# The order of the recurrence's and the cell's tanh on ScalarE in a fused attention, RNN, LSTM and expert kernel

**Trace summary.** How to read it: one execution, slowest core, us unless ns; L and a number is a source line. 1 busy time by engine, 2 the same in 40 slices (tenths; PEclk the granted TensorE clock), 3 DMA queues, 4 the chain that set the end, 5 groups by cost and what they waited for, 6 DMA issues and landing times.

```text
span 616.8 us, 15682 instructions
## 1 busy us (share of the span) xinstructions
PE 522.3 (85%) x5315; PEld 404.9 (66%) x5315; DVE 331.1 (54%) x1728; ACT 240.8 (39%) x1312; POOL 190.2 (31%) x499
## 2 busy tenths in 40 slices
PE   6668699869978999799969996998979779878882
PEld 6244286457847885588558955796458667757772
DVE  2883345466546565566556654666455444443437
ACT  1111223224553364526462446244352434443344
POOL 0426645143523443243414251425124111100000
PEclk9957755555795569556965597557655555555558
DMA  7600000000000000000000000000000000000001
GB/s 236 202 1 1 2 1 2 1 2 2 2 3 1 2 2 3 2 2 0 0 0 0 0 0 0 0 1 2 2 1 2 3 1 2 3 1 2 2 0 36
DMA packets 8086, 8.00 MB, mean 13 GB/s; under 512 B 1751, under 2 KB 6492, under 8 KB 8028
## 3 DMA queue, kind: packets, MB, share of 16 engines
q1 hardware_dynamic: 8028, 7.26, 3.8%
HBM read 6.74 MB, written 0.52 MB: 12 GB/s over the span
## 4 chain that ended last, share of the span: by engine, by line
PE 59%; DVE 19%; ACT 10%; issue 6%; POOL 2%; DMA 2%; SPq 1%; DVEq 0%; ACTq 0%; POOLq 0%
PE gates_bank L521 8%; PE y_bank L564 8%; PE k_bank L466 7%; PE k_bank L489 6%; PE gates_bank L525 4%; PE k_bank L446 4%; DVE cell L1002 3%; PE h_bank L552 3%; PE y_bank L552 3%; ACT cell_bank L690 3%; DVE cell_prod L999 3%; PE gates_bank L505 3%; ACT cell L677 3%; DVE h_hi L1006 2%; PE q_bank L453 2%
## 5 line engine op out<-in xcount | busy, mean ns | idle before, releaser
L521 PEld LDWEIGHTS gates_bank<-h_hi,wl_parts 128*128 128x128 f16 x2040 | 93.7, 109 | 62.7 <-DVE h_hi L1006 55.2
L765 POOL TENSOR_TENSOR r_lo<-r_full,r_hi 128x4 f16<-128x4 f32 x256 | 52.0, 203 | 237.1 <-ACT r_full L668 236.7
L999 DVE SCALAR_TENSOR_TENSOR cell_prod<-cell 128x8 f32<-128x8 f32 x256 | 46.7, 183 | 145.6 <-ACT cell L677 143.4
L521 PE MATMUL gates_bank<-h_hi,wl_parts 128*128 128x4 f16 x2040 | 97.0, 169 | 27.2 <-DVE h_hi L1006 26.2
L677 ACT ACTIVATE cell<-gates_bank 128x16 f32<-128x16 f32 x256 | 47.2, 185 | 138.2 <-PE gates_bank L525 134.1
L564 PE MATMUL y_bank<-gel,fw_s 128*128 128x128 f32 x280 | 86.3, 448 | 0.7 <-ACT gel L650 0.2
L690 ACT ACTIVATE cell_bank<-cell 128x4 f32<-128x4 f32 x256 | 45.4, 177 | 87.6 <-DVE cell L1002 87.4
L1006 DVE SCALAR_TENSOR_TENSOR h_hi<-cell,cell_bank 128x4 f16<-128x4 f32 x256 | 40.4, 158 | 63.7 <-ACT cell_bank L690 63.7
L717 POOL TENSOR_TENSOR prod<-q_s,kd_s 128x384 f32<-128x384 f32 x64 | 64.0, 1003 | 25.7 <-ACT q_s L638 15.8
L564 PEld LDWEIGHTS y_bank<-gel,fw_s 128*128 128x128 f32 x280 | 68.3, 325 | 5.2 <-ACT y_all L660 1.6
L552 PE MATMUL y_bank<-x,fw_s 128*128 128x128 f32 x160 | 47.3, 390 | 22.1 <-ACT gel L650 21.8
(11 more groups left out here) (183 smaller groups left out, 929.3 us busy)
## 6 DMA issues: line engine op xcount, KB each, us to landing
fw_s<-in_fw SPq DMA_DIRECT2D x10, 256.0 KB
x_in<-in_xT SPq DMA_DIRECT2D x1, 512.0 KB, 3.5
wk_s<-in_wk SPq DMA_DIRECT2D x1, 512.0 KB, 4.3
wv_s<-in_wv SPq DMA_DIRECT2D x1, 512.0 KB, 5.9
wq_s<-in_wq SPq DMA_DIRECT2D x1, 512.0 KB, 5.6
spread_f<-in_spread SPq DMA_DIRECT2D x1, 512.0 KB
wo_s<-in_wo SPq DMA_DIRECT2D x1, 512.0 KB, 6.3
out_y<-acc SPq DMA_DIRECT2D x1, 448.0 KB, 3.3
```

Source lines behind the costliest of these rows:

```text
L521: pe.matmul(gates_ps[half][:, gate, col, :], wl_parts[:, part, gate * P:(gate + 1) * P], h_hi[:], start=False, stop=False, skip_group_chec ...
L999: dve.scalar_tensor_tensor(cell_prod[:], cell[:, 0:2, :], 1.0, cell[:, 3:5, :], ALU.add, ALU.mult).then_inc(cell_prod_ready, 1)
```

**Starting point.**

| | before |
|---|---|
| time, median of 3 runs | 615.97 us (613.77 to 627.19) |
| profiled execution, its own time | 618.61 us |
| span of the profile | 616.8 us |
| mean granted TensorE clock | 0.632 of full speed |
| PE busy | 522.3 us (85%) |
| DVE busy | 331.1 us (54%) |
| ACT busy | 240.8 us (39%) |
| POOL busy | 190.2 us (31%) |
| chain that ended last | PE 59%, DVE 19%, ACT 10%, issue 6% |

**Reference program.**

```python
# L1, recurrence over t
next_h = jnp.tanh(xw_t + prev_h @ Wh)
# L2, LSTM over t
a = xw_t + prev_h @ Wh
next_c = sigmoid(a_f) * prev_c + sigmoid(a_i) * tanh(a_g)
next_h = sigmoid(a_o) * jnp.tanh(next_c)
# L3, for each of 4 experts and the shared one
h = gelu(x @ w1 + b1); y = h @ w2 + b2
```

**Patch.** On ScalarE, in each step that has both, the recurrence's two tanh (and the wait for rec_done ahead of them) come behind the cell's tanh. Nothing else is altered.

```diff
--- before.py
+++ after.py
@@ -681,13 +681,13 @@
                         act.wait_ge(scale_one_ready, 2)
                         act.reg_load(lstm_back, scale_one[0:1, 1, 0:1].bitcast(mybir.dt.int32))
                         act.reg_load(rec_back, scale_one[0:1, 1, 1:2].bitcast(mybir.dt.int32))
+                    if do_lstm:
+                        act.wait_ge(cell_ready, t + 1)
+                        act.activation(cell_tanh, cell[:, 4, :], ACT.Tanh, scale=0.5).then_inc(cell_tanh_ready, 1)
                     if r is not None:
                         if not (isinstance(i, int) and i < 0) and s % HALF == HALF - LEAD % HALF:
                             need(act, x1_ready, 2 * i + (s + LEAD) // HALF - 1)
                         recurrence(r, s)
-                    if do_lstm:
-                        act.wait_ge(cell_ready, t + 1)
-                        act.activation(cell_tanh, cell[:, 4, :], ACT.Tanh, scale=0.5).then_inc(cell_tanh_ready, 1)
                     if do_attn:
                         if 0 <= s - key_slot < CB:
                             query(i + 2, s - key_slot)
```

**Forecast.** It took each recurrence step as a chain through all engines; 3.2 us lost against 1.6 us gained gave net +1.6 us on 616. Forecast 617.5 us, 612 to 624 in 8 of 10.

**Effect.** Change in run time: +2.4%.

| | before | after |
|---|---|---|
| time, median | 614.87 us (4 runs) | 628.66 us (628.60 to 628.85, 4 runs) |
| ratio to before, 95% interval | | 1.0236 [1.0203, 1.0268] |
| span of the profile | 616.8 us | 627.1 us |
| mean granted TensorE clock | 0.632 | 0.626 |
| DVE busy | 331.1 us | 337.0 us |

The change makes the kernel slower by 2.4%. Before has a fourth run here, 612.91 us. Its run of 627.19 us was a slow one and is left out of the ratio. The profile of before fell on a run of 618.61 us, above its median, so the two traces show 10.3 of the 13.8 us.

A forecast was written before the change was run, and what follows sets the result against it.

The forecast's parts named there:

- the product would move back by half a microsecond: GpSimd's products of q and k: start half a microsecond later, covered because they are used four slots later; no cost.
- The gelu's delay: Slots with three hidden units: the recurrence's pair stands before the gelu TensorE awaits; 21 times 0.15 us, 3.2 us lost.
- The gain: Steps with a rec_input block ahead, at most 16: cell's tanh no longer behind late r_hi; 0.10 us each, 1.6 us gained.
- The danger named: Late r_lo makes TensorE wait in most steps: 0.06 us in each of 256 gives 631 us; slower by over 2%, 0.09.
- 0.24 was forecast: Slack in us between r_lo ready (about 304.05) and the TensorE matmul reading it (304.29); shrinks but holds.

**Why the prediction was wrong.**

**Main cause.** The change makes GpSimd's product of q and k start later, and in the next step VectorE's cell_prod, the first instruction behind the gates' tanh, is held until that product ends. cell_prod went from 0.17 to between 0.36 and 0.50 us in 25 of the 48 steps behind a product, and each of the 25 ended 0.01 to 0.03 us behind a product's end. All 48 cell_prod together took 6.6 us more, and the steps behind the products became 9.5 us longer by the traces, of a measured 628.66 against 614.87 us. Some 5.3 of the 9.5 us lie in the four blocks with 24 of the 25; the other two blocks with products add 4.7 us at a lower TensorE clock. Four things show that the late product brings the loss. With the old order put back only in the 8 slots (steps) of a 32-step block that have a product, the kernel took 614.87 us (before: 614.35) and no cell_prod behind a product was held. With the new order in those slots alone its runs took 620.86 to 632.53 us, with 25 cell_prod held as in the full change. With the product cut to a third, so that it ends in time, the new and the old order took 608.25 and 610.49 us. And with the tanh in their old order and only the product's start moved back, cell_prod was held for 0.75 us and the kernel took 638.22 us.

**The step that failed.** The prediction saw that the product would move back by half a microsecond, and called that covered, since the scores that read it come four slots later. That looks at who needs the result, and not at what runs beside it: the product of 1.00 us ended at 292.83 where cell_prod began at 292.82, without a spare hundredth. GpSimd's queue is in order, r_lo stands ahead of the product, and so whatever delays r_full delays the product. The kernel before starts each product only when the step's cell is made (a wait for cell_ready), and from there it just fitted in ahead of the next cell_prod.

The trace of before had the sign of it. In slots 23 to 30, beside GpSimd's additions of the attention's terms (L740 and L743), 18 cell_prod lasted 0.30 to 0.47 us, and each ended 0.02 to 0.04 us behind one of these additions:

```profile
325.05 0.45 POOL L743 TENSOR_TENSOR att<-pair,term 128x128 f32<-128x128 f32 x1
325.11 0.41 DVE L999 SCALAR_TENSOR_TENSOR cell_prod<-cell 128x8 f32<-128x8 f32 x1 [0.79 <-ACT cell L677]
```

**Why it is held.** cell_prod reads both of its inputs from SBUF, as the product does. VectorE's kd_s and vd_s (the attention's keys and values), with one input from PSUM, took 0.30 and 0.29 us under the running product, as in the kernel before. The same shows on the winning side: before, r_lo ran beside cell, which has two SBUF inputs too, in 180 of the 256 steps, and cell took 0.18 to 0.21 us in 127 of these; now r_lo comes after it, cell has its 0.16 us in 236 of 256 steps (before in 109), and its mean fell from 186 to 172 ns.

The Trainium skill states this in "SBUF — State Buffer", section "Who interferes with whom": a VectorE instruction with two SBUF inputs contends with a GpSimd instruction that reads SBUF, because its second input comes through a read interface that the two share, and one with at most one SBUF input, outside the two-port modes, does not; of the two, the later one waits for the other's end. By that rule cell_prod would end with the product; the trace agrees, 296.31 behind 296.29, and 306.09 behind 306.07 with the product moved back alone.

**The gelu's delay was about right in the steps.** It was put at 3.2 us, for a gelu that now stands behind the recurrence's pair in the slots with three expert units. Those slots became 2.58 us longer, with the gelu 0.12 us later and TensorE's wait 0.65 us instead of 0.50. The total does not show it: with the old order put back in the product slots alone these slots stayed 2.17 us longer, and the kernel took 614.87 against 614.35 us.

**The gain was too large, and there was another.** A cell's tanh freed from a late r_hi was put at 1.6 us. It is freed, it now waits for the cell in all 256 steps; but between the two kernels with the short product the slots with a rec_input became only 0.31 us shorter in sum. Unforeseen was the faster cell; with it a plain step went from 1.64 to 1.61 us.

**The danger named was the wrong one.** The way to slower was put as a late r_lo that makes TensorE wait, up to 631 us. r_lo kept 0.25 us before its matmul (0.24 was forecast), and TensorE's wait for it is 2.6 us in both traces; its wait for the products rose only from 1.7 to 2.3 us. The late r_lo did its harm on GpSimd's own queue, so that the 631 us lie near the measured 628.66 us by luck.

**What stays open.** The size. In steps at a clock of 1.00 in both traces (slots 5 to 8 of block 3) a held cell_prod made the step 0.29 us longer; 25 of these would be 7 us, by estimate. In a second session the same change cost 9.3 us (624.49 against 615.2, ratio 1.0109), with 15 held cell_prod instead of 25, and 6 to 7 us between runs at a like clock. Runs with a lower granted clock are longer: block 4 of the changed kernel, with one held cell_prod, had 0.60 of full speed where it had 0.68 before, a mix of the levels 1.2 and 2.4 GHz, and took 3.8 us longer, and all four runs of the 628.66 us were at 0.618 to 0.626. How much of the 13.8 us is the held cell_prod, and how much that lower clock, and whether the one brings the other, was not isolated.

**What to carry to other kernels.**

When an instruction moves, follow everything behind it in its queue and in the queues that it feeds, and ask of each not only who needs its result but what it will now run beside. A GpSimd instruction that reads SBUF belongs in the stretches in which VectorE does nothing urgent with two SBUF inputs; in the tight chain here the order of two tanh of 0.17 us decided whether 1.00 us of GpSimd work fitted in. A duration that differs between two traces for an untouched instruction is the first thing to look for.

**What the runs showed of the hardware.**

The wait for GpSimd shows as a longer duration of cell_prod, not as idle time before it: it counts as busy (DVE 337.0 us instead of 331.1), and the list of waits does not name GpSimd. The hold grows with the overlap: a product that ran on 0.46 us into cell_prod's time (295.83 to 296.29) made it 0.48 us, one that ran on 0.73 us (305.34 to 306.07) made it 0.75 us. A hold did not always cost time: with the product moved back alone, four cell_prod of block 5 lasted over 0.4 us, and slots 5 to 12 of that block, at a clock of 0.69 in both traces, took 17.63 us with them and 17.59 us before. And one kernel's runs can lie 6 to 7 us apart with its granted clock: the kernel with the old order and a third of the product took 603.3 us at 0.645 and 610.5 us at 0.622.
